# A gated delta-rule attention layer on eight cores: the lowest level of its triangular solve done by elementwise products, with new instruction orders

## The chip, the cores and the metric

The kernel runs on the 8 cores of one Trainium2 chip. Each core computes 128 of the 1024 rows of the output, and all cores run the same program on their own copy of the weights, without talking to one another. The metric is the device time of the slowest core in microseconds. Everything is float32.

## The reference

The input x is (2, 512, 256). After a layer norm, an attention layer with 16 heads of 128 by 128 and a feed-forward layer are computed from the same normed input, and both are added to x. The part that matters here is the attention scan, for each head:

```python
q, k, v = silu(conv4(x @ q_w)), silu(conv4(x @ k_w)), silu(conv4(x @ v_w))
gk   = -exp(A_log) * softplus(x @ f_w1 @ f_w2 + dt_bias)     # a decay for each key channel and step
beta = sigmoid(x @ b_w)
q, k = l2norm(q) * 128 ** -0.5, l2norm(k)
for t in range(512):
    S   = S * exp(gk[t])[:, None]
    err = v[t] - k[t] @ S
    S   = S + beta[t] * outer(k[t], err)
    o[t] = q[t] @ S
out = (rms_norm(o) * o_norm_w * sigmoid(gate)) @ o_w
```

## The kernel before

The work goes by pairs of heads: 8 groups `g`, each with 2 heads by 4 chunks of 128 steps, so 8 blocks (`BLK`) for the keys and 2 more (`PAIR`) for the queries of the core's own last chunk. Within a chunk the steps are coupled by a lower triangular 128x128 system. Its inverse R is built by doubling, in 7 levels. At level `l` neighbouring runs of 2^l steps are joined:

- GpSimd scales one half of `kq` and of `k` by the decay totals of the runs (`scale(g, l)`, lines 365, 369 and 374: three operations);
- TensorE makes the level's scores, keys times scaled keys and queries (`scores(g, l)`, line 495 for levels 0 to 4, line 503 for level 5, lines 506 and 509 for level 6). Levels 0 to 4 work in 32x32 tiles, four for each block, with 16 columns each: 32 products for one level, which the trace shows as 64 records;
- VectorE masks them out of PSUM into `at_q` and `aq_q` (`level_masks`, lines 1290 and 1292);
- TensorE forms `x_product(g, l)` (line 528) with the transposed R that VectorE made (`turn_r`, line 1326), ScalarE copies it out (`x_out`, line 1054), TensorE forms `r_product(g, l)` (line 543), and VectorE subtracts it from R (`update_r`, line 1332).

At level 0 the runs are single steps, so each entry joins one even and one odd step: R is still diagonal, its diagonal is `coef`, and its odd columns get one entry each.

After the levels, `scan_state`, `scan_u` and `scan_out` (lines 589, 605 and 619) carry the state over the four chunks, with `right_side` (line 1354), `next_state` (lines 1366 and 1370) on VectorE and `u_out` (line 1020) on ScalarE between them. Projections are on TensorE at line 475 (512 columns for k, v and g; 131 for q); the convolutions are on VectorE at line 1247 (`conv_k`, `conv_v` and `conv_q`, three taps for each of two heads: six operations each). `root` (line 331) is a power on GpSimd for the norms of keys and queries, which `scaled_v` (line 1413) waits for. `sums_of_products` (line 637) is four products of a matrix of ones with 384 columns each. `key_sums` (lines 1391 to 1397) gives `coef`.

Each engine executes one list of such steps in its own order, written out by hand: `first_steps`, then `body(b, m, s, f)` for seven rounds, then `last_steps`. In `body`, b, m, s and f are four groups at successive stages: b is projected, m goes through its low levels, s through its high levels and its scan, and f is normed and put out. Steps wait for each other by counting semaphores alone, so an engine whose next step isn't ready stands still, whatever stands behind that step.

## Time and profile before

| | |
|---|---|
| median of 3 runs | 431.63 us (431.6 to 435.75) |
| the profiled execution | 431.81 us |
| its span on the slowest core (core 0) | 430.0 us |
| spans of the 8 cores | 421.8 to 430.0 us |
| mean granted TensorE clock of core 0 | 0.897 |
| TensorE busy (matmul) | 363.8 us, 85% |
| VectorE busy | 260.6 us, 61% |
| GpSimd busy | 250.0 us, 58% |
| ScalarE busy | 195.0 us, 45% |

The profiled execution is an execution of its own, 1.8 us longer than the span from its first to its last instruction. The granted clock is a share of TensorE's 2.4 GHz: it is 1.0 or 0.5 at any one time, and numbers between are means.

### The profile page before, as it was taken

What the parts mean: (1) busy time and instruction counts of PE and PEld (TensorE: products, weight loads), DVE (VectorE), ACT (ScalarE), POOL (GpSimd) and SP (SyncE); (2) the same over time, 40 slices, a digit from 0 to 9 for tenths busy, and PEclk for the clock granted to TensorE, in tenths of its full rate; (3) what the DMA queues carried; (4) which work ended last, traced back from release to release, by engine and by line L of the source; (5) the groups of instructions that cost most, each with busy time, mean ns of one, the idle gap of its engine ahead of it and who ended that gap; (6) DMA issues with size and microseconds to landing.
All of it is one profiled execution on the core that took longest, in us unless ns stands there. A gap on an engine that the chain in (4) does not pass through costs nothing.

```text
span 430.0 us, 22221 instructions; the slowest of 8 cores (421.8 to 430.0 us)
## 1 busy us (share of the span) xinstructions
PE 363.8 (85%) x9912; PEld 271.3 (63%) x9912; DVE 260.6 (61%) x630; ACT 195.0 (45%) x375; POOL 250.0 (58%) x233
## 2 busy tenths in 40 slices
PE   0876847998996987998999879898999789987987
PEld 0533545676764775666767756676676576766974
DVE  3236566648773784478657776587568743474363
ACT  1386344644472365435653465346543720332221
POOL 3006647894687447784688369835893697445000
PEclk9988956999599996999899999998999955996799
DMA  7202002000008000400030003000200010012000
GB/s 198 95 0 101 5 3 67 3 4 5 5 4 318 7 4 3 127 3 5 5 124 6 5 5 104 25 5 5 65 3 5 3 55 12 5 30 88 14 2 13
DMA packets 5423, 16.50 MB, mean 38 GB/s; under 512 B 848, under 2 KB 1744, under 8 KB 4944
## 3 DMA queue, kind: packets, MB, share of 16 engines
q1 hardware_dynamic: 4464, 14.48, 10.4%
q8 instruction: 78, 1.28, 1.2%
q10 hardware_dynamic: 864, 0.60, 0.5%
q14 instruction: 17, 0.14, 0.1%
HBM read 14.94 MB, written 0.13 MB: 35 GB/s over the span
## 4 chain that ended last, share of the span: by engine, by line
PE 62%; DVE 15%; issue 11%; POOL 6%; ACT 5%; DMA 1%; DVEq 0%; ACTq 0%; POOLq 0%
PE ps L475 15%; PE ps L528 6%; PE ps L495 5%; PE ps L543 5%; DVE v L1247 4%; PE ps L605 4%; PE ps L619 3%; PE ps L589 3%; PE ps L506 2%; PE ps L572 2%; PE ps L580 2%; PE ps L645 2%; DVE k L1247 2%; DVE q L1247 2%; PE ps L730 2%
## 5 line engine op out<-in xcount | busy, mean ns | idle before, releaser
L365 POOL TENSOR_TENSOR kq<-kq,level_matrices 128x640 f32<-128x640 f32 x48 | 66.9, 1394 | 71.8 <-PE ps L495 68.8
L369 POOL TENSOR_TENSOR k<-k,level_matrices 128x512 f32<-128x512 f32 x48 | 56.0, 1167 | 0.0
L1247 DVE SCALAR_TENSOR_TENSOR k<-level_matrices,wa,k 128x511 f32<-128x511 f32 (+2 forms) x48 | 40.3, 882 | 13.5 <-ACT level_matrices L935 12.5
L495 PE MATMUL ps<-kq,k 128*32 128x16 f32 (+1 forms) x2560 | 33.6, 193 | 11.3 <-issue 9.6
L475 PE MATMUL ps<-xnT,wa 128*128 128x131 f32 (+1 forms) x128 | 39.7, 444 | 1.5 <-ACTq L1004 1.0
L1247 DVE SCALAR_TENSOR_TENSOR v<-level_matrices,wb,v 128x511 f32<-128x511 f32 (+2 forms) x48 | 40.6, 897 | 0.2 <-DVE aq_q L1292 0.2
L543 PE MATMUL ps<-r_q,level_matrices 32*32 32x16 f32 x2560 | 31.8, 183 | 9.9 <-issue 8.6
L543 PEld LDWEIGHTS ps<-r_q,level_matrices 32*32 32x32 f32 x2560 | 27.1, 110 | 20.3 <-issue 15.2
L495 PEld LDWEIGHTS ps<-kq,k 128*32 128x32 f32 x2560 | 28.2, 116 | 18.5 <-issue 12.5
L1054 ACT ACTIVATE level_matrices<-ps 128x128 f32<-128x128 f32 x40 | 11.2, 281 | 59.4 <-PE ps L528 59.4
L528 PEld LDWEIGHTS ps<-t_q,level_matrices 32*32 32x32 f32 x2048 | 23.3, 112 | 23.1 <-issue 14.8
L528 PE MATMUL ps<-t_q,level_matrices 32*32 32x16 f32 x2048 | 27.2, 185 | 12.3 <-DVE t_q L1326 5.8
L1020 ACT ACTIVATE u<-ps 128x256 f32<-128x256 f32 x32 | 12.3, 385 | 53.7 <-PE ps L605 53.7
L475 PE MATMUL ps<-xnT,wb 128*128 128x512 f32 x64 | 35.2, 676 | 0.9 <-issue 0.9
L347 POOL TENSOR_TENSOR kq<-k,a 128x1024 f32<-128x1024 f32 x8 | 19.0, 2372 | 24.2 <-ACT q L970 24.2
L1354 DVE TENSOR_TENSOR rhs<-vn,ps 128x256 f32<-128x256 f32 x24 | 10.0, 415 | 31.2 <-PE ps L589 31.2
L475 PEld LDWEIGHTS ps<-xnT,wa 128*128 128x128 f32 x128 | 19.4, 194 | 13.4 <-issue 13.3
L933 ACT ACTIVATE v<-ps,wb 128x512 f32<-128x512 f32 x16 | 11.0, 687 | 33.4 <-PE ps L475 33.4
L335 POOL TENSOR_TENSOR tiny<-tiny,powers 128x2 f32<-128x2 f32 x8 | 5.6, 697 | 32.6 <-DVE tiny L1426 32.6
L1332 DVE TENSOR_TENSOR r_q<-r_q,ps 128x128 f32<-128x128 f32 x40 | 11.3, 282 | 20.3 <-PE ps L543 19.6
L390 POOL TENSOR_TENSOR r_t<-r_q,cst 128x1024 f32<-128x1024 f32 x8 | 15.2, 1895 | 11.8 <-DVE r_q L1332 11.8
L374 POOL TENSOR_TENSOR level_matrices<-level_matrices 128x320 f32<-128x320 f32 (+4 forms) x40 | 21.6, 541 | 0.0
(159 smaller groups left out, 838.5 us busy)
## 6 DMA issues: line engine op xcount, KB each, us to landing
wa<-in_rows_a SPq DMA_DIRECT2D x8, 652.0 KB, 6.4
wb<-in_rows_b SPq DMA_DIRECT2D x8, 392.0 KB, 4.8
wc<-in_o_w SPq DMA_DIRECT2D x8, 256.0 KB, 4.9
d<-in_w_gate SPq DMA_DIRECT2D x1, 1024.0 KB, 9.8
d<-in_w_up SPq DMA_DIRECT2D x1, 1024.0 KB, 11.8
level_matrices<-in_w_down SPq DMA_DIRECT2D x1, 1024.0 KB, 4.8
small<-in_small_w SPq DMA_DIRECT2D x1, 280.0 KB, 6.8
k_hat<-in_x SPq DMA_DIRECT2D x2, 128.0 KB, 3.1
```

Of the source, the lines that this page charges most:

```text
L347: pool.tensor_tensor(kq_heads[:, :, 0:SEQ], by_head(k_s[p][:, :]), a_heads[:, :, 0:SEQ], ALU.mult)\
L365: pool.tensor_tensor(second, second, before[:, :, 0].unsqueeze(2).broadcast_to([P, n, run]), ALU.mult)\
L369: pool.tensor_tensor(first, first, keys_before.unsqueeze(3).broadcast_to([P, PAIR, SEQ >> l, run]), ALU.mult).then_inc(sem["scaled"], 1)
L374: pool.tensor_tensor(after, before[:, :, 0], before[:, :, 1], ALU.mult).then_inc(sem["scaled"], 1)
L390: pool.tensor_tensor(r_t[g % 2][:, :].rearrange("p (c n i) -> p c n i", c=BLK, n=NQ), r_q[:, :].rearrange("p (c i) -> p c i", c=BLK).unsqu ...
L475: last = pe.matmul(out, w[:, w_at:w_at + P], src[:, k, first:] if kts > 1 else src[:, :], start=(k == 0), stop=(k == kts - 1))
L495: last = pe.matmul(out[quad(n)], keys[:, quad(n)], columns[:, :, quad(n)].rearrange("p b (n two s) -> p b n two s", two=2, s=1 << l)[:, :, ...
L528: last = pe.matmul(x_small[quad(n), QH * cc:QH * (cc + 1)], in_blocks(at_q[l])[quad(n), cc, :], halves(t[quad(n), cc, :], l, 0), start=Tru ...
L543: last = pe.matmul(ru_small[quad(n), QH * cc:QH * (cc + 1)], in_blocks(x_q[l])[quad(n), cc, :], halves(in_blocks(r_q)[quad(n), cc, :], l, ...
L589: last = pe.matmul(seq_a[:, e * P:(e + 1) * P], ext_block(kq[p], e, c), state[c % 2][:, e * P:(e + 1) * P], start=True, stop=True)
L605: last = pe.matmul(seq_b[:, e * P:(e + 1) * P], key_block(r_t[p], e, c), rows, start=True, stop=True)
L1247: dve.scalar_tensor_tensor(y, x, taps[:, at:at + 1], y, ALU.mult, ALU.add)\
```

## The change

Level 0 no longer uses the tiles. GpSimd forms the products of even keys with odd scaled keys (and odd scaled queries) channel by channel, in two operations (`pair_products`), right behind `first_scales`. Four products with the matrix of ones, 160 columns each, sum them over the channels (`pair_scores`, in place of 32 products in `scores(g, 0)`). `x_product(g, 0)`, `x_out(g, 0)`, `r_product(g, 0)` and `update_r(g, 0)` go. In their place four products of ones with the diagonal R, 256 columns each on 32 rows, spread the coefficients along the rows (`spread_c`), and three VectorE operations of 128 columns form the entries (`join_pairs`). `scale(g, 1)` waits for `pair_products`, no longer for level 0's scores.

All orders are new. On GpSimd `root` moves from ahead of `scale(m, 1)` to behind `spread_queries(s)`, and levels 2 to 5 of a group come at the start of the next round. On ScalarE the silu of q and k and their squares come a round earlier, at its end. TensorE's new round is, in short (digits are levels, or chunks for the scan): `scores(s,4)`, `x(s,3)`, sums(m), `r(s,3)`, `scan_out(f,3)`, `scores(s,5)`, `turn_v(s,0)`, `x(s,4)`, `project_g(b,0)`, `r(s,4)`, `turn_v(s,1)`, `scores(s,6)`, `x(s,5)`, `r(s,5)`, `project_k(b,0)`, `project_g(b,1)`, `turn_half(s)`, `turn_keys(s)`, `x_half(s)`, `r_half(s)`, `project_k(b,1)`, `scan_u(s,0)`, `scan_out(s,0)`, `pair_scores(m)`, `scores(m,1)`, `spread_c(m)`, `scan_state(s,1)`, `project_v(m,0)`, `turn_o(f)`, `scan_u(s,1)`, `scores(m,2)`, `scan_out(s,1)`, `x(m,1)`, `scan_state(s,2)`, `out_product(f)`, `project_q(b)`, `project_v(m,1)`, `r(m,1)`, `scan_u(s,2)`, `scores(m,3)`, `scan_out(s,2)`, `scan_state(s,3)`, `x(m,2)`, `r(m,2)`, `project_gate(m)`, `scan_u(s,3)`. The diff, cut to the new functions, GpSimd's order and VectorE's round:

```diff
+            def pair_products(g):
+
+                k_heads, kq_heads = by_head(k_s[g % 2][:, :]), by_head(kq[g % 2][:, :])
+                pool.wait_ge(sem["scaled"], SCALES * g + 2)
+                wait(pool, sem["scores_ready"], SC_PER_PAIR * (g - 1) + 1)
+                for at, first, source, n in ((0, 0, 0, SEQ), (BLK * HALF, OWN, SEQ, P)):
+                    last = pool.tensor_tensor(
+                        pairs[:, at:at + PAIR * n // 2].rearrange("p (e i) -> p e i", e=PAIR),
+                        k_heads[:, :, first:first + n].rearrange("p e (i two) -> p e i two", two=2)[:, :, :, 0],
+                        kq_heads[:, :, source:source + n].rearrange("p e (i two) -> p e i two", two=2)[:, :, :, 1],
+                        ALU.mult)
+                last.then_inc(sem["pairs_ready"], 1)
...
-                pool.wait_ge(sem["scores_ready"], SC_PER_PAIR * g + l)
                 if l == 1:
+                    pool.wait_ge(sem["pairs_ready"], g + 1)
                     pool.wait_ge(sem["k_sq"], g + 1)
                     pool.wait_ge(sem["qk_ready"], g + 1)
+                else:
+                    pool.wait_ge(sem["scores_ready"], SC_PER_PAIR * g + l)
...
                 first_scales(0)
+                pair_products(0)
                 scale(0, 1)
-                scale(0, 2)
-                scale(0, 3)
-                scale(0, 4)
-                scale(0, 5)
-                spread_queries(0)
-                root(0)
...
                 if s is not None:
+                    scale(s, 2)
+                    scale(s, 3)
+                    scale(s, 4)
+                    scale(s, 5)
+                    spread_queries(s)
+                    root(s)
                     scale(s, 6)
                     spread_blocks(s)
                     scale(s, 7)
...
                 if m is not None:
-                    root(m)
+                    pair_products(m)
                     scale(m, 1)
-                    scale(m, 2)
-                    scale(m, 3)
-                    scale(m, 4)
-                    scale(m, 5)
-                    spread_queries(m)
...
+                scale(7, 2)
+                scale(7, 3)
+                scale(7, 4)
+                root(7)
+                scale(7, 5)
                 scale(7, 6)
+                spread_queries(7)
                 spread_blocks(7)
                 scale(7, 7)
...
+            def pair_scores(g):
+
+                pe.wait_ge(sem["pairs_ready"], g + 1)
+                wait(pe, sem["sc_free"], SC_PER_PAIR * g)
+                for n in range(NQ):
+                    last = pe.matmul(sc[0][quad(n), 0:(BLK + PAIR) * QH], sb["ones"][:, :],
+                                     pairs[:, :].rearrange("p (c n i) -> p c n i", n=NQ, i=QH)[:, :, n, :],
+                                     start=True, stop=True)
+                last.then_inc(sem["scores_ready"], 1)
...
-                wait(pe, sem["sc_free"], use if l in (0, LEVELS - 1) else use - 1)
+                wait(pe, sem["sc_free"], use if l == LEVELS - 1 else use - 1)
...
+            def spread_c(g):
+
+                wait(pe, sem["r_updated"], STEPS * g)
+                pe.wait_ge(sem["r_begun"], g + 1)
+                for n in range(NQ):
+                    last = pe.matmul(c_row[quad(n), :], sb["ones"][quad(n), :], r_q[quad(n), :],
+                                     start=True, stop=True)
+                last.then_inc(sem["c_row_ready"], 1)
...
                 wait(pe, sem["r_updated"], STEPS * g)
                 pe.wait_ge(sem["at_ready"], (LEVELS - 1) * g + l + 1)
-                if l == 0:
-                    pe.wait_ge(sem["r_begun"], g + 1)
-                else:
-                    pe.wait_ge(sem["t_ready"], SMALL * g + l)
-                t = in_blocks(r_q if l == 0 else t_q)
+                pe.wait_ge(sem["t_ready"], SMALL * g + l)
+                t = in_blocks(t_q)
...
-                pe.wait_ge(sem["xb_ready"], step(g, l))
+                pe.wait_ge(sem["xb_ready"], product(g, l))
...
-                wait(dve, sem["x_ready"], step(g - 1, l))
+                if l > 0:
+                    wait(dve, sem["x_ready"], product(g - 1, l))
...
+            def join_pairs(g):
+
+                a_c, both = (x_q[0][:, BLK * QH * n:BLK * QH * (n + 1)].rearrange("p (c n) -> p c n", c=BLK)
+                             for n in range(2))
+                odd = [block_halves(ap, 0, 1)[:, :, :, 0] for ap in (at_q[0], c_row, r_q[:, :])]
+                dve.wait_ge(sem["at_ready"], (LEVELS - 1) * g + 1)
+                dve.tensor_tensor(a_c, odd[0], coef[:, :].unsqueeze(2).broadcast_to([P, BLK, QH]), ALU.mult)\
+                   .then_inc(sem["joined"], 1)
+                dve.wait_ge(sem["joined"], 2 * g + 1)
+                dve.wait_ge(sem["c_row_ready"], g + 1)
+                dve.tensor_tensor(both, a_c, odd[1], ALU.mult).then_inc(sem["joined"], 1)
+                dve.wait_ge(sem["joined"], 2 * g + 2)
+                dve.tensor_tensor(odd[2], odd[2], both, ALU.subtract).then_inc(sem["r_updated"], 1)
...
-                dve.wait_ge(sem["r_prod"], step(g, l))
+                dve.wait_ge(sem["r_prod"], product(g, l))
...
+                if s is not None:
+                    level_masks(s, 3)
+                    conv_v(s, 1)
+                    update_r(s, 2)
+                    conv_v(s, 2)
+                    turn_r(s, 3)
+                if m is not None:
+                    products(m)
+                if s is not None:
+                    conv_v(s, 3)
+                    level_masks(s, 4)
+                    update_r(s, 3)
+                    turn_r(s, 4)
+                    scaled_v(s, 0)
+                    level_masks(s, 5)
+                if m is not None:
+                    turn_sums(m)
+                    key_sums(m)
                 if f is not None:
-                    gate(f)
+                    query_factors(f)
+                if s is not None:
+                    update_r(s, 4)
+                    turn_r(s, 5)
+                    level_masks(s, 6)
+                    update_quads(s)
+                    scaled_v(s, 1)
+                if m is not None:
+                    begin_r(m)
...
+                    next_state(s, 0)
+                if m is not None:
+                    level_masks(m, 0)
+                if s is not None:
+                    gate(s)
+                if m is not None:
+                    level_masks(m, 1)
+                if s is not None:
                     right_side(s, 1)
+                if m is not None:
+                    join_pairs(m)
+                if f is not None:
+                    gated(f)
+                if m is not None:
+                    turn_r(m, 1)
+                if s is not None:
+                    next_state(s, 1)
+                    right_side(s, 2)
+                if m is not None:
+                    level_masks(m, 2)
                 if b is not None:
                     conv_k(b, 1)
-                if m is not None:
-                    update_r(m, 0)
-                    level_masks(m, 1)
-                    turn_r(m, 1)
-                if s is not None:
-                    next_state(s, 1)
-                if m is not None:
-                    level_masks(m, 2)
-                if b is not None:
                     conv_k(b, 2)
-                if f is not None:
-                    gated(f)
-                if b is not None:
+                    conv_q(b, 1, 2, 3)
                     conv_k(b, 3)
-                if s is not None:
-                    right_side(s, 2)
-                if m is not None:
-                    update_r(m, 1)
-                    turn_r(m, 2)
-                    level_masks(m, 3)
-                if s is not None:
-                    next_state(s, 2)
-                if b is not None:
-                    conv_q(b, 1, 2, 3)
-                if m is not None:
-                    conv_v(m, 1)
-                if s is not None:
-                    right_side(s, 3)
-                if m is not None:
-                    update_r(m, 2)
-                    turn_r(m, 3)
-                if s is not None:
-                    query_factors(s)
-                if m is not None:
-                    conv_v(m, 2)
-                    conv_v(m, 3)
-                if b is not None:
-                    products(b)
-                if m is not None:
-                    level_masks(m, 4)
-                    update_r(m, 3)
-                    turn_r(m, 4)
-                if b is not None:
-                    turn_sums(b)
-                if m is not None:
-                    level_masks(m, 5)
                 if f is not None:
                     add_out(f)
                 if m is not None:
-                    update_r(m, 4)
-                    turn_r(m, 5)
-                    scaled_v(m, 0)
-                    scaled_v(m, 1)
-                    level_masks(m, 6)
-                    update_quads(m)
-                if b is not None:
-                    key_sums(b)
+                    update_r(m, 1)
+                if s is not None:
+                    next_state(s, 2)
+                if m is not None:
+                    turn_r(m, 2)
+                if s is not None:
+                    right_side(s, 3)
```

## Rows read from the trace of the kernel before

**Rows 1.** The page: busy time of TensorE, and the chain's shares by engine.

```profile
PE 363.8 (85%) x9912; PEld 271.3 (63%) x9912; DVE 260.6 (61%) x630; ACT 195.0 (45%) x375; POOL 250.0 (58%) x233
...
PE 62%; DVE 15%; issue 11%; POOL 6%; ACT 5%; DMA 1%; DVEq 0%; ACTq 0%; POOLq 0%
```

**Rows 2.** Waits of TensorE: line and releaser, total us, times, longest.

```profile
PE ps L495 <- issue: 9.6, 7, 3.2
PE ps L543 <- issue: 8.6, 7, 2.1
PE ps L528 <- DVE t_q L1326: 5.8, 8, 2.6
```

**Rows 3.** Timeline, TensorE: start, us, instruction; two starts of the sums of products.

```profile
251.18 0.85 PE L637 MATMUL ps<-squares,ones 128*32 128x384 f32 x8 [0.43 <-DVE squares L1378]
...
294.42 0.85 PE L637 MATMUL ps<-squares,ones 128*32 128x384 f32 x8
```

**Rows 4.** The chain at full clock, start and us of each step on TensorE.

```profile
187.13 0.66 PE ps L543 x54
187.79 0.64 PE ps L605 x4
188.43 0.68 PE ps L495 x51
...
189.48 0.90 PE ps L475 x8
190.38 0.44 PE ps L619 x4
190.82 0.66 PE ps L528 x54
191.48 1.91 PE ps L475 x4
...
378.18 1.06 PE ps L672 x4
```

**Rows 5.** Timeline, VectorE, in the round from 197 to 242 us.

```profile
236.27 1.40 DVE L1247 SCALAR_TENSOR_TENSOR k<-level_matrices,wa,k 128x509 f32<-128x509 f32 x2
238.60 0.42 DVE L1354 TENSOR_TENSOR rhs<-vn,ps 128x256 f32<-128x256 f32 x1 [0.94 <-PE ps L589]
...
239.63 0.25 DVE L1290 TENSOR_TENSOR level_matrices<-ps,cst 128x128 f32<-128x128 f32 x1
...
241.12 0.61 DVE L1370 SCALAR_TENSOR_TENSOR state<-state,tiny,ps 128x128 f32<-128x128 f32 x2 [1.14 <-PE ps L619]
241.64 1.81 DVE L1247 SCALAR_TENSOR_TENSOR q<-raw_q,wa,q 128x128 f32<-128x128 f32 x6
```

**Rows 6.** Line 1391: count, ns min/median/max, first and last start, form.

```profile
L1391 DVE TENSOR_SCALAR tiny<-sums x8: 367/1051/2103, 38.7 to 349.7; 128x10 f32<-128x10 f32 x8
```

**Rows 7.** Timeline, GpSimd, in the round from 197 to 242 us.

```profile
211.47 1.90 POOL L390 TENSOR_TENSOR r_t<-r_q,cst 128x1024 f32<-128x1024 f32 x1 [1.04 <-DVE r_q L1332]
...
220.77 1.95 POOL L331 TENSOR_TENSOR tiny<-tiny,powers 128x10 f32<-128x10 f32 x1
223.11 1.83 POOL L365 TENSOR_TENSOR kq<-kq,a 128x640 f32<-128x640 f32 x1 [0.39 <-PE ps L495]
224.90 1.50 POOL L369 TENSOR_TENSOR k<-k,a 128x512 f32<-128x512 f32 x1
```

**Rows 8.** Timeline, GpSimd, in the first steps.

```profile
39.98 1.82 POOL L365 TENSOR_TENSOR kq<-kq,a 128x640 f32<-128x640 f32 x1 [0.91 <-PE ps L495]
```

**Rows 9.** Stretch from 105 us: length, busy PE, PEld, DVE, ACT, POOL, granted clock, DMA.

```profile
105.00:117.00 12.00, 10.55 (x376) 8.47 (x375) 9.76 (x21) 6.44 (x12) 6.44 (x6) 0.58 0.02 5
```

**Rows 10.** Timeline, TensorE: level 3 of the first and last group, and one hand-over.

```profile
66.25 0.93 PE L528 MATMUL ps<-t_q,level_matrices 32*32 32x16 f32 x52 [0.98 <-DVE t_q L1326]
...
358.38 1.22 PE L619 MATMUL ps<-u,k_hat 128*128 128x128 f32 x4 [0.47 <-ACT u L1020]
...
381.49 0.72 PE L528 MATMUL ps<-t_q,level_matrices 32*32 32x16 f32 x64
```

More of the change, by code:

```diff
@@ L302, in loads @@
                 if s == GROUPS - 1:
-                    sp.wait_ge(sem["r_prod"], step(s, SMALL))
+                    sp.wait_ge(sem["r_prod"], product(s, SMALL))
                     sp.dma_start(w_down, io["w_down"]).then_inc(sem["down_loaded"], 16)
@@ L577, in r_half @@
                 for e in range(PAIR):
-                    pe.wait_ge(sem["xb_ready"], step(g, LEVELS - 1, e))
+                    pe.wait_ge(sem["xb_ready"], product(g, LEVELS - 1, e))
                     for c in range(NCH):
@@ L814, in body @@
                 if s is not None:
+                    scan_u(s, 0)
                     scan_out(s, 0)
                 if m is not None:
-                    x_product(m, 0)
+                    pair_scores(m)
                     scores(m, 1)
-                    project_v(m, 0)
+                    spread_c(m)
                 if s is not None:
@@ L838, in body @@
                 if s is not None:
-                    scan_state(s, 2)
+                    scan_u(s, 2)
                 if m is not None:
@@ L1041, in t_out @@
                     act.wait_ge(sem["tt_ready"], PAIR * g + e + 1)
-                    wait(act, sem["x_ready"], step(g - 1, LEVELS - 1, e))
+                    wait(act, sem["x_ready"], product(g - 1, LEVELS - 1, e))
                     act.activation(t_h[0:HALF, e * NCH:(e + 1) * NCH, :],
@@ L1047, in x_out @@
             def x_out(g, l):
-                act.wait_ge(sem["x_ready"], step(g, l))
-                if g == 0 and l == 0:
+                act.wait_ge(sem["x_ready"], product(g, l))
+                if g == 0 and l == 1:
                     act.wait_ge(sem["zeroed"], 1)
-                wait(act, sem["r_prod"], step(g - 1, l))
+                wait(act, sem["r_prod"], product(g - 1, l))
                 if l < SMALL:
@@ L1060, in x_half_out @@
                 for e in range(PAIR):
-                    act.wait_ge(sem["x_ready"], step(g, LEVELS - 1, e))
-                    wait(act, sem["r_prod"], step(g - 1, LEVELS - 1, e))
+                    act.wait_ge(sem["x_ready"], product(g, LEVELS - 1, e))
+                    wait(act, sem["r_prod"], product(g - 1, LEVELS - 1, e))
                     act.activation(x_h[HALF:, e * NCH:(e + 1) * NCH, :],
@@ L1315, in begin_r @@
                 wait(dve, sem["r_spread"], g)
-                wait(dve, sem["r_prod"], step(g - 1, SMALL))
+                wait(dve, sem["r_prod"], product(g - 1, SMALL))
                 dve.tensor_tensor(r_q[:, :].rearrange("p (c i) -> p c i", c=BLK),
@@ L1334, in update_quads @@
             def update_quads(g):
-                dve.wait_ge(sem["r_prod"], step(g, SMALL))
+                dve.wait_ge(sem["r_prod"], product(g, SMALL))
                 dve.wait_ge(sem["r_spread"], g + 1)
@@ L1634, in last_steps @@
                 add_out(LAST - 1)
-                gate(LAST)
                 normalize(LAST)
```

276 lines of the change are left out of this document (130 added, 146 removed).

## The prediction, made blind

> **What bounds the kernel now.** I read the page first. TensorE is busy 85% of the span and holds 62% of the chain that ended last, and 11% of it is "issue", time in which the engine waited for nothing the profile shows [rows 1]. The reader is to see that neither VectorE (61%) nor GpSimd (58%) is full. Then the waits of TensorE: the largest in the rounds are again "issue", 9.6 and 8.6 us at the small products of lines 495 and 543, and only 5.8 us is put down to VectorE's transpose [rows 2]. Third, the length of a round from the sums of products of one group to the next: 294.42 - 251.18 = 43.24 us, at full clock [rows 3]. Adding up the steps of a round at their full-clock cost [rows 4] gives about 37.8 us of work, so some 5.5 us of each such round is lost: about 1 us in waits for other engines, the rest in gaps and stretched bursts among the small products, for which the profile names no cause; I suppose that the instructions come late. From level 3 of group 0 (66.25) to level 3 of group 7 (381.49) seven rounds take 315.2 us [rows 10], so 45.0 on average; dips of the clock to 0.5 account for most of what lies over 43.24. The first steps take 66 us, the last 48.5.
>
> **What the change takes from TensorE.** Level 0's scores, x product and r product cost 0.68 + 0.66 + 0.66 = 2.0 us a group [rows 4]. For the new products the nearest row is the sums of products, also four products with ones: 384 columns each in 0.85 us [rows 3]. `pair_scores` has 160 columns each, so 0.35 by columns alone; I take 0.4. `spread_c` has 256 columns each on 32 rows: 0.57 by the same row if the four run side by side; one after another at the projection's pace (1.91 us for two of 512 columns, 1.87 ns a column [rows 4]) it would be 1024 x 1.87 ns = 1.9. I take 0.6, with 1.9 kept as the upper end, since the sums of products are the nearer shape. So TensorE's work falls by 1.0 us a round, from 37.8 to 36.8 (to 38.1 at the upper end). Three of fifteen bursts of 64 records go as well, and with them some "issue".
>
> A rule of the Trainium skill speaks against this change. The row shows 32 products of 16 columns, in four row groups and all into one bank, in 0.66 us [rows 4], where 512 columns in a row at 1.87 ns would be 0.96; so here the row groups do overlap in part. TensorEngine Tiling (Array Packing), section Restrictions and Gotchas, states that different row tiles cannot access the same PSUM bank at the same time; `spread_c` is just that, and by the rule it would cost the serial 1.9 us.
>
> **What it adds elsewhere.** On GpSimd, `pair_products` is 640 products at a stride of two; the nearest row is line 365 at level 1, 640 elements in 1.83 us [rows 7]. I take 1.9. It stands exactly where `root` stood (1.95 us [rows 7]), which moves behind `spread_queries`. ScalarE loses a copy of about 0.3 us, which nobody waits for. On VectorE three operations of 128 columns replace one; at 0.25 to 0.28 each [rows 5] plus hand-overs the join takes 1.0 us in place of 0.3. It comes between `right_side(s,1)` and the transpose, while TensorE has `project_v` (1.91) and more ahead of `x(m,1)`: hidden.
>
> **Where the new orders put the waits.** I follow a round with the durations above.
>
> A. VectorE's run of convolutions. After `right_side(s,2)` (0.36 as spaced) it does masks (0.4), `conv_k` 1, `conv_k` 2, `conv_q`, `conv_k` 3 (3 x 1.40 + 1.75 [rows 5]), `add_out` 0.34, `update_r` 0.25 and `next_state(s,2)` 0.57: 7.85 us from the end of `scan_state(s,2)`. TensorE has between that and `scan_state(s,3)` only 1.06 + 0.90 + 1.91 + 0.66 + 0.64 + 0.68 + 0.44 = 6.3 [rows 4]. It waits 1.55.
>
> B. From there `right_side` and masks (1.5 with the state product ahead), `conv_v` 1, `update_r`, `conv_v` 2 and the transpose end 5.1 us later; TensorE reaches `x(s,3)` after 4.1. It waits 1.0.
>
> C. `x(s,5)` needs `turn_r(s,5)`, which now stands behind `scaled_v`, masks 5, `turn_sums`, `key_sums` and `query_factors`. `key_sums`' first operation has only ten columns, yet takes 1.05 us in the median, between 0.37 and 2.10 [rows 6]; I take 1.1. VectorE is done 10.0 us after `x(s,3)` starts, TensorE is there after 8.4. It waits 1.6 (0.9 with the least of that row, up to 2.6 with the most).
>
> D. GpSimd's chain from `spread_blocks` to `scale(m,1)`'s second operation: 211.47 to 226.40 before [rows 7], less 0.96 of waiting there and about equal otherwise, so 13.85 us. TensorE now arrives 1.4 earlier and waits 1.4 at `scores(m,1)`. C and D are one chain: what C loses less, D takes up in part.
>
> E. Steps now side by side with nothing between: `scan_u(s,0)` and `scan_out(s,0)`, `x(s,5)` and `r(s,5)`, `x(m,2)` and `r(m,2)`. Each pays the copy on ScalarE; the one such place shown cost 0.47 [rows 10]. Together 1.3.
>
> Sum: 1.55 + 1.0 + 1.6 + 1.4 + 1.3 = 6.9, so the round is 36.8 + 6.9 = 43.7 us plus what "issue" remains outside these waits. In them, if that is so, the queue can catch up, and there are fewer small products: I take 0.5 of the present 4.5 (bounds 0 and 2). A round of 44.2 against 43.24 is +0.9, seven times +6.4 us.
>
> **First and last steps.** GpSimd's first scaling ended at 39.07; level 1 began at 39.98, after 0.91 us of waiting for level 0's scores [rows 8]. Now `pair_products` ends about 41.0 and the scores of level 1 can run at 44.8, some 1 us later than before; but the x and r chain of level 0 goes, and the levels run ahead. Following VectorE, `x(0,3)` starts at 64 where it was 66.25: -2.3 (bounds -5 and +2). In the last steps 19.7 us lie between `x(7,3)` and `scan_u(7,0)` for 11.2 us of work, partly at half clock; the new order has hardly a convolution ahead of the transposes, and I get 15 at full clock. I take -3 of that (0 to -5), as the clock there isn't mine to choose.
>
> Total: 431.8 + 6.4 - 2.3 - 3.0 = 432.9 for the profiled execution; the median is 0.2 lower: **432.7 us**. Some 1% (4.3 us) is what a measurement of this kernel can tell from no change.
>
> **Rivals.**
> 1. TensorE's work sets the time and the runs A and B don't bite, because TensorE comes later than I think (a gap of "issue" inside a stretch eats its wait) or VectorE's convolutions run in its idle time. For it: 9.6 + 8.6 = 18 us of "issue" at two lines alone, and no wait for the transpose over 2.6 us now [rows 2]. Without A and B the round is 41.7, -1.5 each: 432.7 - 17 = 416; half of that, 424. I write 420.
> 2. Slower: the clock. In the twelve microseconds from 105 TensorE idled 1.45 us and then ran at half clock: the stretch's mean granted clock is 0.58, its levels being 2.4 and 1.2 GHz [rows 9]. The new round has four waits of 1 to 1.6 us, each round again. If A or C drops the clock in every round, ten microseconds of work take some 4.5 more, of which the waits for VectorE and GpSimd absorb half: +2 a round over the present loss. It decides from the point where a wait exceeds about 1.5 us. 432.7 + 12 = 445.
> 3. `spread_c` runs one after another: +1.3 for 8 groups, 443. This is what the skill's rule (TensorEngine Tiling (Array Packing), Restrictions and Gotchas) would give; the overlap in the row above speaks against it.
> 4. Level 0 was never on the path, and the new orders are worth nothing either way: 431.6.
>
> **Chances.** My forecast 0.40 (427 to 439), rival 1 0.31, rival 2 0.20, rival 3 0.05, rival 4 0.04. Faster by over 1%: rival 1 and a little of the forecast, 0.35. Within 1%: 0.31. Slower: the upper part of the forecast with rivals 2 and 3, 0.34. The range reaches to both: 418 to 446; the likeliest case alone has 427 to 439.
>
> **What would show each step.** `spread_c` near 0.6 us and `pair_scores` near 0.4 in the timeline; "issue" at lines 495 and 543 well under 18 us; waits of TensorE for VectorE's state (`next_state`), 1.5 us in each of six rounds, for its transpose ahead of levels 3 and 5, and for GpSimd at level 1's scores, none of which is there now; a round of about 44 us at clock 1.0; `x(0,3)` at 64. I would be wrong if the waits at `scan_state(s,3)` are missing, or if the granted clock's mean moves by more than 0.03 from 0.897.

## The result and the profile after

| | time, median | against the kernel before, with its 95% interval |
|---|---|---|
| before, beside it | 432.24 us (4 runs) | |
| changed | 446.02 us (442.86 to 447.71, 4 runs) | 1.0293 [1.0208, 1.0378] |

The change makes the kernel 2.9% slower. The forecast was 432.7, its own range 427 to 439; the measured time lies 13 us above it, at the upper end of the whole range, where rival 2 (the clock, 445) stood. The profiled execution took 442.86 us, its span was 441.1 on core 7, 11.1 more than before.

The page of the changed kernel, parts 1 and 2: busy time, and the granted clock in 40 slices.

```profile
PE 364.3 (83%) x8504; PEld 262.3 (59%) x8504; DVE 273.8 (62%) x646; ACT 192.2 (44%) x366; POOL 267.7 (61%) x249
...
PEclk9987965999779989998899977995999885895999
```

TensorE is busy for as long as before (364.3 against 363.8 [rows 1]) though it has less to do. The waits of its engine show new names (us in total, times, longest):

```profile
PE ps L580 <- issue: 11.6, 9, 1.9
...
PE ps L626 <- DVE state L1410: 9.1, 8, 1.4
PE ps L580 <- ACT level_matrices L1082: 4.3, 11, 0.4
PE ps L656 <- ACT u L1048: 4.3, 9, 0.5
PE ps L526 <- POOL k L388: 4.2, 6, 1.3
...
PE ps L584 <- ACT level_matrices L1085: 3.4, 7, 0.5
PE ps L526 <- issue: 2.9, 4, 1.2
```

Line 626 is `scan_state`, 580 `r_product`, 656 `scan_out`'s state part, 526 the small scores, 584 `r(s,5)`. Set against [rows 2]: "issue" at the small scores went from 9.6 to 2.9, at the r product it stayed (8.6, now 11.6); the waits for VectorE's state and for GpSimd at level 1 are nearly all new (0.7 and 0.4 before), and those for ScalarE's copies have grown (at the r product from 1.3 to 4.3).

Where it lies: `x(0,3)` starts at 65.38 (before 66.25), `x(7,3)` at 393.64 (before 381.49 [rows 10]), so seven rounds take 328.3 in place of 315.2, +13.0; the first steps give back 0.9, the last 1.0.

One round on TensorE (timeline of core 7: start, length, what; in brackets the wait ahead of it):

```profile
199.84 0.71 PE L626 MATMUL ps<-state,kq 128*128 128x128 f32 x4 [1.38 <-DVE state L1410]
200.48 0.73 PE L565 MATMUL ps<-t_q,level_matrices 32*32 32x16 f32 x64
201.59 0.96 PE L580 MATMUL ps<-r_q,level_matrices 32*32 32x16 f32 x64 [0.39 <-ACT level_matrices L1082]
202.48 1.22 PE L496 MATMUL ps<-g1T,wb 128*128 128x128 f32 x4
203.50 1.06 PE L642 MATMUL ps<-rhs,r_t 128*128 128x128 f32 x4
...
205.39 0.73 PE L565 MATMUL ps<-t_q,level_matrices 32*32 32x16 f32 x64
206.10 0.85 PE L674 MATMUL ps<-squares,ones 128*32 128x384 f32 x8
206.88 0.59 PE L580 MATMUL ps<-r_q,level_matrices 32*32 32x16 f32 x48
208.60 0.41 PE L580 MATMUL ps<-r_q,level_matrices 32*32 32x16 f32 x16 [1.13 <-issue]
208.94 0.80 PE L661 MATMUL ps<-u,aq 128*128 128x128 f32 x2
...
218.46 0.69 PE L584 MATMUL ps<-r_q,level_matrices 32*32 32x32 f32 x32 [0.48 <-ACT level_matrices L1085]
...
228.89 0.71 PE L656 MATMUL ps<-u,k_hat 128*128 128x128 f32 x4 [0.47 <-ACT u L1048]
229.53 0.48 PE L505 MATMUL ps<-pairs,ones 128*32 128x160 f32 x8
230.73 0.75 PE L526 MATMUL ps<-kq,k 128*32 128x16 f32 x64 [0.72 <-POOL k L388]
231.41 0.63 PE L552 MATMUL ps<-r_q,ones 32*32 32x256 f32 x8
```

The windows of the same stretch (length; busy PE, PEld, DVE, ACT, POOL; granted clock, DMA):

```profile
196.00:200.00 4.00, 2.62 (x131) 2.24 (x120) 4.00 (x13) 3.63 (x6) 2.10 (x2) 1.00 0.01 4
200.00:204.00 4.00, 3.61 (x139) 3.36 (x140) 3.00 (x8) 2.28 (x3) 1.25 (x2) 0.72 0.18 39
204.00:208.00 4.00, 3.47 (x187) 2.44 (x187) 4.00 (x8) 1.53 (x6) 2.41 (x2) 0.85 0.36 140
208.00:212.00 4.00, 3.40 (x56) 3.12 (x55) 0.85 (x4) 1.29 (x2) 3.44 (x4) 0.57 0.01 4
```

TensorE stops for 1.38 us at `scan_state(s,3)`, then for 0.39 at `r(m,2)`, and from about 202 its products take half as long again and more: `scan_u` 1.06 us where [rows 4] has 0.64. It stops again for 1.13 of "issue", and the next products are slow again. On cores 0 and 1 the fall of the next round lasts 10.2 us, and there every product in it runs without a gap: it costs work, not waits.

The same place can be counted over all cores. Each kernel passes `scan_state(s,3)` 56 times in its rounds (seven on each of eight cores). Behind it the clock falls within 4 us in 36 of them in the changed kernel, where TensorE has stood 1.32 us in the median, and in 11 before, where it stood 0.04.

All eight cores together, one profiled execution of each kernel (means; "clock loss" is the span times one less the granted clock, so half of the time spent at the lower level; "other waits" are TensorE's waits for other engines without the long one at the start):

| kernel | span | clock | clock loss | PE busy | PE idle | issue | other waits |
|---|---|---|---|---|---|---|---|
| before | 427.2 | 0.900 | 42.6 | 362.6 | 64.6 | 26.1 | 23.2 |
| changed | 437.3 | 0.874 | 55.0 | 363.5 | 73.8 | 13.0 | 46.0 |
| e1_old_orders | 444.2 | 0.887 | 50.2 | 358.3 | 85.9 | 17.7 | 52.9 |
| e2_new_orders_tiles | 496.8 | 0.818 | 90.6 | 397.5 | 99.3 | 21.1 | 63.9 |
| e6_old_orders_placed | 431.6 | 0.902 | 42.4 | 353.2 | 78.4 | 22.6 | 40.5 |
| e7_old_orders_mended | 431.0 | 0.888 | 48.4 | 359.1 | 71.9 | 15.7 | 41.6 |
| e8_two_pairs_parted | 440.9 | 0.857 | 62.9 | 369.9 | 71.0 | 15.4 | 40.7 |
| e10_placed_and_mended | 425.1 | 0.907 | 39.4 | 353.9 | 71.2 | 20.4 | 35.9 |
| g1_before_delay | 435.6 | 0.888 | 49.0 | 367.3 | 68.3 | 20.7 | 32.6 |
| g2_before_two_delays | 448.7 | 0.863 | 61.7 | 376.8 | 71.9 | 15.2 | 41.9 |

From before to changed the span grows by 10.1: idle time by 9.2 (other waits +22.8, issue -13.1), busy time by 0.9. Against some 8 us of work saved (eight groups of 1.0, the prediction's figure), the busy time should have fallen to 355, so about 9 us of it come from the clock (of 12.4 us more clock loss, the rest falls into idle time). The profiles of e3, e5, e9 and f1 came from executions disturbed on some of the cores, so they have no row here, and only their waits and single stretches are used.

### The profile page after: what moved, and what is told of

Read it like the earlier page. It is cut to its first block and busy times, and to the rows that moved or that the text cites. A ratio compares the mean times of both kernels' runs of the same rounds, so it can differ in the third digit from the quotient of the medians.

```text
span 441.1 us, 19435 instructions; the slowest of 8 cores (432.5 to 441.1 us)
## 1 busy us (share of the span) xinstructions
PE 364.3 (83%) x8504; PEld 262.3 (59%) x8504; DVE 273.8 (62%) x646; ACT 192.2 (44%) x366; POOL 267.7 (61%) x249
## 5 line engine op out<-in xcount | busy, mean ns | idle before, releaser
L384 POOL TENSOR_TENSOR kq<-kq,level_matrices 128x640 f32<-128x640 f32 x48 | 70.9, 1477 | 92.3 <-PE ps L526 77.8
L496 PE MATMUL ps<-xnT,wa 128*128 128x131 f32 (+1 forms) x128 | 42.6, 468 | 2.3 <-ACTq L965 1.3
L580 PE MATMUL ps<-r_q,level_matrices 32*32 32x16 f32 x2048 | 28.6, 189 | 15.9 <-issue 11.6
L1272 DVE SCALAR_TENSOR_TENSOR k<-level_matrices,wa,k 128x511 f32<-128x511 f32 (+2 forms) x48 | 35.7, 793 | 9.3 <-ACT level_matrices L963 7.9
L526 PE MATMUL ps<-kq,k 128*32 128x16 f32 (+1 forms) x2048 | 26.9, 194 | 7.3 <-POOL k L388 4.2
L526 PEld LDWEIGHTS ps<-kq,k 128*32 128x32 f32 x2048 | 23.1, 117 | 14.9 <-POOL k L388 7.4
L626 PE MATMUL ps<-state,kq 128*128 128x128 f32 x96 | 17.4, 305 | 9.4 <-DVE state L1410 9.1
L496 PE MATMUL ps<-f1T,wa 128*128 128x512 f32 x32 | 21.4, 761 | 2.6 <-ACTq L980 1.2
L1029 ACT ACTIVATE z<-ps,wa 128x512 f32<-128x512 f32 x16 | 11.0, 687 | 26.7 <-PE ps L496 26.5
L1453 DVE TENSOR_TENSOR vn<-ps,tiny 128x512 f32<-128x512 f32 x16 | 11.1, 692 | 18.3 <-PE ps L682 17.5
```

The lines of the kernel that those rows point to most:

```text
L384: pool.tensor_tensor(second, second, before[:, :, 0].unsqueeze(2).broadcast_to([P, n, run]), ALU.mult)\
L496: last = pe.matmul(out, w[:, w_at:w_at + P], src[:, k, first:] if kts > 1 else src[:, :], start=(k == 0), stop=(k == kts - 1))
L526: last = pe.matmul(out[quad(n)], keys[:, quad(n)], columns[:, :, quad(n)].rearrange("p b (n two s) -> p b n two s", two=2, s=1 << l)[:, :, ...
L580: last = pe.matmul(ru_small[quad(n), QH * cc:QH * (cc + 1)], in_blocks(x_q[l])[quad(n), cc, :], halves(in_blocks(r_q)[quad(n), cc, :], l, ...
L626: last = pe.matmul(seq_a[:, e * P:(e + 1) * P], ext_block(kq[p], e, c), state[c % 2][:, e * P:(e + 1) * P], start=True, stop=True)
L1272: dve.scalar_tensor_tensor(y, x, taps[:, at:at + 1], y, ALU.mult, ALU.add)\
```

## The experiments

### Halves of the change: level 0 alone, orders alone

e1_old_orders: the new level 0 in the old orders, piece for piece.

```diff
-                    scores(m, 0)    ->    pair_scores(m)      # same place
-                    x_product(m, 0) ->    spread_c(m)
-                    update_r(m, 0)  ->    join_pairs(m)
-                    root(m)         ->    pair_products(m); root behind scale(m, 3)
```

> The new level 0 in the old orders (pair_products right ahead of scale(m,1), root behind scale(m,3), pair_scores, spread_c and join_pairs each in the place of what they replace). Theory T, that the new orders' waits of TensorE cost the time and that level 0 itself saves: TensorE has 1.0 us less a group and fewer issue waits, so 422 to 428 us; waits of TensorE for VectorE's state stay under 2 us. Rival R, that the new level 0 itself costs (GpSimd's longer chain, VectorE's join): 437 us or more, with waits for GpSimd at line 526.

Measured: 452.84 us, 1.0479 [1.0399, 1.056]: the time of rival R, but with the waits at lines 505 and 565 and not at 526.

```profile
PE ps L565 <- DVE t_q L1358: 19.5, 11, 2.8
...
PE ps L505 <- POOL pairs L363: 10.9, 6, 3.5
```

TensorE's busy time fell by 4.3 us and its idle time rose by 21: in the old places TensorE waits up to 3.5 us for GpSimd's products, and up to 2.8 for the transpose that now stands behind three joins. The new level 0 needs new places.

e2_new_orders_tiles: the new orders with the old level 0, its x product where `spread_c` stands, its r product behind `project_v(m,0)`, `scale(m,1)` waiting for level 0's scores again.

```diff
-                    pair_products(m)
                     scale(m, 1)          # waits for scores(m, 0)
-                    pair_scores(m)
+                    scores(m, 0)
-                    join_pairs(m)
+                    update_r(m, 0)
```

> The new orders with the old level 0 in the tiles. Theory T: slower than the changed kernel or equal, 446 to 456 us, the 1.1 to 1.4 us waits for VectorE's state in each round still there. Rival R: level 0 was the culprit, so about 430 to 436 us, as before the change.

Measured: 503.58 us, 1.1654 [1.1575, 1.1733], far over both.

```profile
PE ps L499 <- POOL k L373: 24.1, 7, 3.5
```

The new orders put level 0's scores late, because `pair_products` lets GpSimd go on without them. With the tiles GpSimd waits for them and TensorE for GpSimd, 3.5 us each round, at a clock of 0.818. So the two halves need one another: neither half alone can be read as its share of the 2.9%.

### The same level 0, placed into the old orders

e6_old_orders_placed takes the waits of e1 away.

```diff
 GpSimd   first_scales(m); +pair_products(m); output_root(f); scale(m, 1..3); root(m)
 TensorE  project_k(b, 1); +pair_scores(m); scan_out(s, 0); +spread_c(m); scores(m, 1)
 VectorE  right_side(s, 1); +join_pairs(m); conv_k(b, 1); level_masks(m, 1); turn_r(m, 1)
```

> The new level 0 in the old orders again, but placed: pair_products ahead of output_root, pair_scores behind project_k(b,1), spread_c ahead of the scores of level 1, join_pairs ahead of conv_k 1. Theory P, that level 0's elementwise form is sound and it was its place in the queues that cost (pair_scores waited 1.8 us a round for GpSimd, the transpose behind the join 1.8 us a round): the waits at line 505 go from 10.9 to under 2 us, those for the transpose from 19.5 to under 8, the time to 424 to 434 us. Rival S, that the join and the longer chain cost wherever they stand: 442 us or more.

Measured: 438.43 us, 1.0107 [1.0024, 1.0191], between the two. The pairs are waited for only in the first steps, the transpose for 12.2 us. From the sums of products of group 1 to those of group 7 it takes 269.6 us (medians over the cores), where before takes 267.9 and the changed kernel 278.4. But its first steps lose 6 us: the join stands behind group 1's convolutions.

```profile
59.98 1.05 PE L565 MATMUL ps<-t_q,level_matrices 32*32 32x16 f32 x64 [4.90 <-DVE level_matrices L1322]
```

e7_old_orders_mended moves the join, the transpose and the masks ahead of those convolutions, and does the same in each round.

```diff
 first steps, VectorE   level_masks(0, 0); +join_pairs(0); +turn_r(0, 1); +level_masks(0, 1); conv_k(1, 1)
 first steps, TensorE   project_g(1, 1); pair_scores(0); +spread_c(0); project_v(0, 0); scores(0, 1)
 round, VectorE         join_pairs(m); +turn_r(m, 1); +level_masks(m, 1); conv_k(b, 1)
```

> The old orders with level 0's pieces placed as in e6_old_orders_placed (438.43), with its two shown losses mended. In the first steps project_g(1,1) goes ahead of pair_scores(0), spread_c(0) right behind it, and join_pairs(0), turn_r(0,1) and masks 1 ahead of group 1's convolutions (TensorE waited 3.47 us for the pairs and 4.90 us for masks that stood behind 5.27 us of conv_q). In each round turn_r(m,1) and masks 1 go ahead of conv_k(b,1) (x(m,1) waited 1.43 us for the transpose). Theory M, placement alone kept the shorter level 0 from paying: x(0,3) starts at 62 to 66 instead of 73.06, the waits for the transpose fall from 12.2 us to under 4, and the time is 424 to 431. Rival N, what is taken from one wait comes back as another, as issue or as half clock: 434 to 440 with x(0,3) near 66 and TensorE's summed waits in the rounds within 3 us of e6's.

Measured: 437.34 us, 1.0116 [1.0007, 1.0225]: rival N.

```profile
PE ps L642 <- DVE rhs L1400: 18.3, 15, 2.8
```

Up to the sums of group 1 it takes 68.1 us in place of 76.1. The rounds give all of it back, 278.5 us: masks 1 wait for scores 1, the convolution behind them pushes `next_state(s,1)` and the right sides, and `scan_u` (line 642) waits for them, 18.3 us in place of 5.3.

e10_placed_and_mended: e6's rounds with e7's first steps.

> The rounds of e6_old_orders_placed and the first steps of e7_old_orders_mended, nothing else. Medians over the eight cores: from the sums of products of group 1 to those of group 7 e6 takes 271.2 us (before 268.1, the changed kernel 278.4), up to those of group 1 e7 takes 68.1 (before 70.0, e6 76.1), and behind the last both take 84.5 (before 90.4, changed 91.4). Theory S, the stretches add up: 423.8 in the middle of the cores against 428.4 before, so 1% under the kernel before, 427 to 432. Rival G, what the first steps save is given back in the rounds, as in e7 (278.4): 434 to 439.

Measured: 430.41 us (12 runs), 0.994 [0.9901, 0.9979]: theory S. The three stretches are 67.8, 272.6 and 85.1 us (before 70.0, 267.9 and 90.1; the expectation's 271.2 and 268.1 for the middle one are 269.6 and 267.9 as medians of the traces).

```profile
PEclk9987976999699898999899979995998996997799
...
PE ps L565 <- DVE t_q L1358: 8.9, 8, 1.6
PE ps L580 <- issue: 6.5, 8, 1.4
PE ps L642 <- DVE rhs L1400: 5.5, 12, 0.7
```

TensorE is busy 8.7 us less than before, idle 6.6 more, at a clock of 0.907. It is the fastest kernel of this study, by 0.6%. The gain lies in the first and last stretches; in the rounds it is still 4.7 us slower than before. The last stretch is as short in e6 and e7, so that part comes with the new level 0 as it is placed there. The first steps were reordered as well, and a kernel before with its first steps reordered alone was not tried, so that part is not shown to be level 0's. Against the changed kernel its rounds are 5.8 us shorter and its last stretch 6.3.

### The changed kernel's waits, taken away one by one

e3_vector_order: `conv_k(b,3)` and `add_out(f)` behind `next_state(s,2)` (against A), `turn_r(s,3)` and the products ahead of `conv_v(s,2)` (against B), masks 4 ahead of `conv_v(s,3)`.

> The changed kernel with only VectorE's order altered: conv_k 3 and add_out go behind next_state(s,2), the transpose of level 3 goes ahead of conv_v 2. Theory T: the wait of TensorE ahead of scan_state(s,3) (9.1 us in eight waits) goes, some of it comes back later in the round; with it some of the half-clock stretches that follow it: 436 to 441 us, mean clock up from 0.875 by 0.01 or more. Rival C, that the clock falls for its own reasons and the waits only take up slack: 443 to 447 us, clock unchanged.

Measured: 452.29 us (445.35 to 456.52), 1.0431 [1.0366, 1.0497], above the ranges of both and no better than changed. The state's waits fall from 9.1 to 5.6 only, "issue" at line 580 keeps its 11.5, and the mean clock is 0.851 to 0.872 in its five executions, where the changed kernel has 0.872 to 0.876 in four. TensorE now stands 0.7 us at `scan_state(s,3)`, and the clock still falls behind it in 26 of 56.

e9_state_earlier: the first of these edits alone.

```diff
-                    conv_k(b, 3)
-                    add_out(f)
                     update_r(m, 1); next_state(s, 2); turn_r(m, 2)
+                    conv_k(b, 3)
                     right_side(s, 3)
+                    add_out(f)
```

> The changed kernel with one edit on VectorE: conv_k(b,3) and add_out(f), 1.75 us, go behind next_state(s,2), so that scan_state(s,3) needn't wait for them. Theory A, this wait costs what it lasts: its 9.1 us of waits fall to 1 to 2 us and the time to 437 to 441. Rival B, the convolution only moves on to the next item, right_side(s,3) and the transposes ahead of x(s,3), which then make TensorE wait, or the freed time becomes issue and half clock: 443 to 450, with TensorE's summed dependency waits within 3 us of the changed kernel's 45.8.

Measured: 455.03 us, 1.0499 [1.0383, 1.0615]. Rival B, and more than it said. Core 2:

```profile
202.49 0.71 PE L626 MATMUL ps<-state,kq 128*128 128x128 f32 x4 [0.70 <-DVE state L1410]
...
211.49 1.05 PE L565 MATMUL ps<-t_q,level_matrices 32*32 32x16 f32 x64 [4.06 <-DVE t_q L1352]
```

This is wait B: `x(s,3)` waits for the transpose, 13.6 us over seven times on this core. In the changed kernel it doesn't show, because TensorE, held up by A, by "issue" and by the clock, comes later than VectorE. So it looks as if VectorE's run of convolutions is one block that has to be paid once.

e5_both_orders: e3, and the three pairs of neighbours on TensorE (E) parted by project_k(b,0), pair_scores(m) and project_gate(m).

> As the kernel with VectorE's order altered, and TensorE's three neighbouring pairs parted as well (project_k between x and r of level 5, pair_scores between scan_u and scan_out of chunk 0, project_gate between x and r of level 2). Theory T: another 0.47 + 0.48 + 0.39 us a round less waiting, so 5 to 9 us below the kernel with VectorE's order alone: 428 to 435 us. Rival C: no more than 2 us below it.

Measured: 473.01 us, 1.0967 [1.0892, 1.1043], far above both.

```profile
PE ps L496 <- DVEq L1460: 12.2, 11, 1.8
```

`project_g(b,1)` now waits for a bank that VectorE frees at the end of a chain that starts at the later `r(s,5)`. e8_two_pairs_parted keeps that pair together and parts the other two, without e3:

```diff
                     scan_u(s, 0)
+                    pair_scores(m)
                     scan_out(s, 0)
-                    pair_scores(m)
...
                     x_product(m, 2)
+                    project_gate(m)
                     r_product(m, 2)
-                    project_gate(m)
```

> The changed kernel with two of its neighbouring pairs on TensorE parted: pair_scores(m) between scan_u(s,0) and scan_out(s,0), project_gate(m) between x(m,2) and r(m,2). x(s,5) and r(s,5) stay side by side, since parting them made project_g(b,1) wait for its bank in e5_both_orders. Theory E, the waits for ScalarE's copies cost what they last: 0.47 + 0.39 us a round go, 6 us in seven rounds, 438 to 442. Rival D, they are hidden behind the next wait (scores(m,1) on GpSimd, scan_state(s,3) on VectorE), which grows by as much: 444 to 449, with the wait at scores(m,1) at 0.9 us or more.

Measured: 449.19 us, 1.0368 [1.0256, 1.048]: rival D's time, and its sign is there, as the waits for GpSimd at line 526 grow from 4.2 to 7.4 us on the slowest core. All other waits together still fall from 46.0 to 40.7 us, nearly the 6 that theory E took away, and 2.8 us of idle time go; but the clock falls to 0.857 and busy time rises by 6.4, which neither named. On core 3:

```profile
201.20 0.71 PE L626 MATMUL ps<-state,kq 128*128 128x128 f32 x4 [1.38 <-DVE state L1412]
...
203.52 1.05 PE L580 MATMUL ps<-r_q,level_matrices 32*32 32x16 f32 x64
...
218.64 1.11 PE L682 MATMUL ps<-cst,v 128*128 128x128 f32 x4
```

After wait A the clock is at its lower level from `r(m,2)` to the second `turn_v`, 16 us, with no wait in between. Taking out small waits behind A did not keep the clock up.

### Waits and the clock

g1_before_delay and g2_before_two_delays put idle transposes on VectorE into the kernel before.

```diff
+                    delay(7)         # 7 transposes of 256 columns, 2.6 us, nobody reads them
                     next_state(s, 2)
...
+                    delay(7)         # g2 only
                     turn_r(m, 5)
```

> The kernel before, with seven idle transposes (2.6 us) on VectorE ahead of next_state(s,2) in each of seven rounds, 1.1 us of which VectorE would have waited there anyway. That puts the suspected wait, about 1.5 us a round, into the old orders. Theory T (a wait costs itself and half-clock time behind it): 15 to 25 us more, 447 to 458. Rival C (waits cost only themselves, and partly displace issue waits): 5 to 11 us more, 438 to 444.

> The kernel before with 7 idle transposes (2.6 us) on VectorE at two places of each round: ahead of next_state(s,2), as in g1_before_delay (which alone gave 440.51 with 8.1 us of waits for the state), and ahead of turn_r(m,5) near the end of the round. Theory W, a wait of TensorE costs about its own length, whatever its number: if the second delay makes waits of 1 to 1.5 us a round, 445 to 451, at a clock of 0.875 to 0.89. Rival C, more stops in each round bring the clock down more than in proportion: over 452, clock under 0.87. Rival S, the second delay falls into slack: 439 to 443.

Measured: g1 440.51 us, 1.0155 [1.0081, 1.0229]; g2 454.42 us, 1.052 [1.0405, 1.0636]. Both times are those of rival C, so one wait costs less than theory T said and two cost more than theory W; but g1's rival C had waits cost only themselves, and that is not what the profile shows. g1 makes the same wait as A:

```profile
PE ps L590 <- DVE state L1377: 8.1, 8, 1.4
```

g2 makes two more, at the transposes:

```profile
PE ps L533 <- DVE t_q L1333: 10.0, 6, 1.9
PE ps L590 <- DVE state L1377: 9.3, 8, 1.4
...
PE ps L529 <- DVE t_q L1333: 5.0, 6, 2.6
```

In both, TensorE's work is that of before. In g1 the other waits grow by 9.4 us, issue gives back 5.4, idle time grows by 3.7, and busy time by 4.7: a little over half of the wait's cost is clock. Behind the delayed `scan_state(s,3)` the clock falls within 4 us in 41 of 56 passes, where it was 11. In g2 it is +18.7, -10.9, +7.3, and +14.2 busy, at 0.863, with a fall in 47 of 56. So a wait of 1.4 us in each round is in part made up for by less "issue", and comes back as a lower clock, and by the spans the second delay costs more (13.1 us) than the first (8.4). That is what the changed kernel shows: +22.8, -13.1, +9.2, and 9 of clock. Not every wait does it: e6 has 17.3 us more of other waits than before, 10.7 of them behind the first 76 us, at a clock of 0.902.

f1_filled_wait fills A in the changed kernel with three idle products.

```diff
                     scan_out(s, 2)
+                    fill(3)          # three products of 256 columns into a free bank
                     scan_state(s, 3)
```

> The changed kernel with three idle products of 256 columns (about 1.3 us, their result is never read) ahead of scan_state(s,3), where TensorE otherwise waits 1.1 to 1.4 us for VectorE. Theory T, that such a wait brings a stretch at half clock: the mean granted clock rises by 0.01 or more and the time falls by 3 to 8 us, to 438 to 443. Rival C, that the waits cost only themselves: 446 to 448 us and the same clock.

Measured: 446.97 to 458.67 us, too far apart for a ratio, and none under the changed kernel's 446.02. The clock does what theory T says, the time does not. TensorE doesn't stand at `scan_state(s,3)` any more, and the clock falls behind it in 1 of 56 passes, where it was 36. The mean clock over the cores is 0.875, 0.880, 0.886 and 0.889 in the four executions, 0.889 in the fastest, against 0.872 to 0.876. But each fill occupies TensorE for 1.46 us (timeline of core 1), as long as the wait did, and new gaps come in elsewhere. Core 1, timeline and then windows:

```profile
253.07 0.71 PE L632 MATMUL ps<-state,kq 128*128 128x128 f32 x4
...
257.41 0.57 PE L496 MATMUL ps<-g1T,wb 128*128 128x128 f32 x2 [1.34 <-issue]
257.77 1.06 PE L648 MATMUL ps<-rhs,r_t 128*128 128x128 f32 x4
```

```profile
249.00:253.00 4.00, 3.99 (x143) 3.29 (x142) 4.00 (x14) 3.58 (x6) 1.87 (x1) 1.00 0.01 4
253.00:257.00 4.00, 2.61 (x134) 2.17 (x134) 3.35 (x10) 2.37 (x4) 1.50 (x3) 1.00 0.16 20
257.00:261.00 4.00, 3.31 (x126) 2.95 (x127) 3.05 (x8) 1.10 (x4) 1.04 (x1) 0.59 0.43 157
```

A is gone (3.99 of 4 us busy), the clock stays up through `scan_state`, and then 1.34 us of "issue" come where none was, and the clock falls behind them. Here an "issue" gap of A's size comes a little later, and is no better for the clock. So filling the wait keeps the clock up in its own place, which shows the wait to be what brings the clock down there, and still doesn't pay.

## Why the prediction went as it did

**The bound, and the work.** TensorE is the busiest engine in each of these kernels, and VectorE and GpSimd are never full. `pair_scores` took 0.48 us (0.4 predicted), `spread_c` 0.63 (0.6), `pair_products` 1.98 (1.9). So the four row groups do run side by side in one bank: 1024 columns in 0.63 us, where one after another would be 1.9, and rival 3 falls. The rule in the Trainium skill's TensorEngine Tiling (Array Packing), Restrictions and Gotchas, on row tiles that share a bank, would have given the 1.9; the measurement decides against it here, where the four write different partitions of the bank. The join took 1.9 us rather than 1.0 (0.69 + 0.29 + 0.95 with hand-overs), hidden as predicted. The saved work is there: e6 has 9.4 us less busy time than before at the same clock.

**The waits, one by one.** A: 1.55 predicted, 0.7 to 1.39 measured in every round, in the predicted place. D: 1.4 predicted, 0.49 to 0.72 in four of the seven rounds (core 7); its chain, 14.93 us less 0.96, is also 13.97 and not the 13.85 written there, which changes little. E: 1.3 predicted, 1.34 at the three places named (0.39 + 0.48 + 0.47), and a fourth, `x_half` to `r_half`, 0.31, which I had not listed. B: 1.0 predicted, absent; e9 shows that it is there (4.06 us) as soon as TensorE is early enough to meet it. C: 1.6 predicted, absent. VectorE is done 11.6 us after `x(s,3)` starts, but TensorE, with its gaps and the slow products, comes only after 11.9 and not 8.4 (round at 205 us). Part of C's price rested on `key_sums`' first operation at 1.1 us, the median of [rows 6]:

```profile
L1431 DVE TENSOR_SCALAR tiny<-sums x8: 173/174/490, 41.7 to 357.6; 128x10 f32<-128x10 f32 x8
```

In the new place it takes 0.17. The trace of before shows what the other 0.9 were (VectorE, then GpSimd):

```profile
123.37 2.10 DVE L1391 TENSOR_SCALAR tiny<-sums 128x10 f32<-128x10 f32 x1
```

```profile
123.09 2.35 POOL L347 TENSOR_TENSOR kq<-k,a 128x1024 f32<-128x1024 f32 x1
```

The small operation starts while GpSimd is at work and ends 0.03 us after GpSimd's operation does. Before, 61 of its 64 occurrences on the eight cores overlap a GpSimd operation, and all but one of them end 0.03 to 0.04 us behind one; the three that overlap none take 0.16. In the changed kernel 56 of 64 overlap none and take 0.17 to 0.18. So its duration was a wait for GpSimd, which the waits of the profile don't show, and it was priced as work. In all, 6.9 us a round were predicted and about 3.3 are there, or 22.8 for the whole kernel.

**"Issue".** I took it from 4.5 to 0.5 a round, 28 us in all. Measured: from 26.1 to 13.0, half of that. At the r products it stays, 11.6 us in the changed kernel, 11.5 in e3, 15.8 in e5, and f1 has it right behind the place where A was.

**The step that failed: the clock.** The sum for a round, 44.2 us, was made at full clock and compared with a full-clock round of before (43.24), so the new waits were given no price in clock; the rest of the loss was to stay the same. The two errors above nearly cancel: per core, idle time was to grow by 1.9 a round, 13, less some 5 in the first and last steps, and grew by 9.2. Saved work of 8 and 9.2 of idle time would have made +1, as forecast. What makes it +10 is the clock: 12.4 us more are lost to it, about 9 of them as busy time. Rival 2 named this with its size (12) and was given 0.20; its point of decision, "a wait exceeds about 1.5 us", is not borne out: the falls stand behind waits of 1.38 in the changed kernel, and behind a gap of 1.34 in f1. Nor was the prediction's own sign reached, a mean clock that moves by more than 0.03: 0.026 was enough.

**First and last steps.** `x(0,3)` came at 65.38, not 64: it waits 2.77 us for the transpose. The last steps gained 1.0, not 3.0. In e6, e7 and e10 the stretch behind the last sums of products is 84.1 to 85.4 us, before 90.1, changed 91.5: that gain comes with the old last orders and the new level 0.

**What stays open.** g1 and g2 show that added waits at `scan_state(s,3)` lower the clock, f1 that the falls behind it go with the wait, and e10 that the same level 0 can be had at 0.907. Why the waits of e6 leave the clock alone isn't settled, nor why e8 and e3, with fewer or shorter waits than the changed kernel, are no faster: e8's busy time shows the clock, but not what keeps it down for 16 us. Whether it is the long run of small products that the new orders put there was not tried.

## What to carry to other kernels

Sum up an order's new waits, but price each at its idle time and again at the clock behind it; here a stop of 1.4 us in each round cost about its own length in all, half of it as slower products, and filling it with idle work won nothing. If the duration of a small operation varies fivefold, look at what else ends when it ends before you price it. Change places one stretch at a time and measure the stretches apart (first steps, rounds, last steps): the new level 0 lost 4.8% in its old places and 2.9% with all orders new, and gained 0.6% with the old orders, its four pieces placed and the first steps mended, with none of that gain in the rounds. A wait that isn't in the trace may only be covered by the one ahead of it.

## What the runs showed of the hardware

- Once the granted clock is down it can stay there through 16 us of products without a gap (e8), and it fell behind an "issue" gap (f1) as behind a wait.
- Behind one place of the program, `scan_state(s,3)`, the clock fell within 4 us in 36 of 56 passes where TensorE had stood 1.32 us (changed), in 11 where it had stood 0.04 (before), in 41 with a delay put in there (g1) and in 1 with the stop filled by products (f1).
- Four products on 32 rows each, into different partitions of one bank, run side by side: 0.63 us for 4 x 256 columns.
- A VectorE operation of ten columns took 0.17 us with no GpSimd operation beside it, and up to 2.10 where one was running; then it ended 0.03 us behind that one.
- "Issue" fell from 26.1 to 13.0 us when other waits grew by 22.8, so about 0.6 us of it for each us of wait; in g1 and g2 the same ratio is 0.57 and 0.58, but in e6 it is 0.2 and in e1 0.28.
